# Conditioned transformer blocks over 32 sequences: three fp16 products in place of fp32 ones, fp16 queries and keys, P.V by eight heads

## The edit

Five weights (w1 and w3, the widening halves of the feed-forwards; q3, k3, v3) are scaled and split once, early in the run, into an fp16 high part and an fp16 rest. Their activations are copied from PSUM to fp16 by ScalarE, and VectorE writes the rest, PSUM less the high part, as fp16. A product is then high x high + high x rest + rest x high: three fp16 matmuls. LayerNorm gains and biases go into the weights and bias columns; the scale is undone in the GELU and in the scores' factor. Queries and keys of both layers become fp16 high parts (ScalarE) and rests (VectorE, from PSUM); the GpSimd subtractions and ScalarE's copies of high parts go. The stacked tiles are fp16. P.V, its copy, its transposes and its division run once for eight heads in a whole bank, with 12 flipped tiles in place of 6. The table of ticks is new.

```diff
-        Qs = [sb(f"Qs{i}", [128, 512], F32R) for i in range(2)]
-        Ks = [sb(f"Ks{i}", [128, 1024], F32R) for i in range(2)]
+        Qs = [sb(f"Qs{i}", [128, 512], FP16) for i in range(2)]
+        Ks = [sb(f"Ks{i}", [128, 1024], FP16) for i in range(2)]
-        PT = units_of("PT", 6)
+        PT = units_of("PT", 12)
...
-                    G.op.tensor_tensor(f32r(QU[x]), QU[x][:, :], QH[x][:, :], ALU.subtract).then_inc(g_q[x], 1)
...
+            def rest(x, ps, sem):
+                V.op.tensor_tensor(lo(x), ps[:, :], hi(x), ALU.subtract).then_inc(sem, 1)
...
+            def projected(t, x):
+                for n, U, a, v in (("q", QT[x], a_q[x], v_q[x]), ("k", KT[x], a_k[x], v_k[x])):
+                    for b in at(t, f"{n}{x}_lo"):
+                        V.wait_ge(a, 2 * b + 2)
+                        for m in range(2):
+                            V.op.scalar_tensor_tensor(out=half(lo(U), m), in0=half(front_bank(x, b), m), scalar=col(f"b{n}{x}", m),
+                                                      in1=half(hi(U), m), op0=ALU.add, op1=ALU.subtract).then_inc(v, 1)
...
-                        S.wait_ge(a, 3 * b + 2)
-                        S.op.activation(f32r(hi), U[:, :], ACT.Copy).then_inc(a, 1)
...
-                    to_cols(MB, bM, a_t2, lambda m: col("g2", m), lambda m: col("beta2", m))
+                    S.op.activation(hi(MB), bM[:, :], ACT.Copy).then_inc(a_t2, 1)
...
+            def split_T(ps, n, at_, x):
+                k0 = 512 * SPLITS[n].chunks
+                for m in range(2):
+                    for k in range(2):
+                        a = at_(m, k)
+                        h, l = WS[n][:, a:a + 128], WS[n][:, k0 + a:k0 + a + 128]
+                        for i, (w, v) in enumerate(((h, hi(x)), (h, lo(x)), (l, hi(x)))):
+                            last = T.op.matmul(half(ps, m), w, v[:, k * 256:k * 256 + 256], start=(k == 0 and i == 0),
+                                               stop=(k == 1 and i == 2))
...
-            def widen(ps, x, w, g):
-                for f in range(2):
-                    for d in range(2):
-                        c = w * 2048 + d * 1024 + (2 * g + f) * 128
-                        last = T.op.matmul(half(ps, f), Wf[:, c:c + 128], half(x, d), start=(d == 0), stop=(d == 1))
+            def widen(ps, x, n, g):
+                return split_T(ps, n, lambda f, d: d * 1024 + (2 * g + f) * 128, x)
...
-                    if u.n % 2 == 1:
-                        T.wait_ge(v_pvn, 2 * (J - 1) + 2)
+                    if u.n % 4 == 3:
+                        T.wait_ge(v_pvn, 3 * (G - 1) + 3)
...
-                    T.wait_ge(a_q[x], 3 * b + 2)
-                    lin_T(front_bank(x, b), f"k{x}", H).then_inc(p_k[x], 1)
+                    T.wait_ge(v_q[x], 2 * b + 2)
+                    linear(front_bank(x, b), "k", H).then_inc(p_k[x], 1)
```

More of the change, by code:

```diff
@@ L33 @@
 ROWS = {n: i for i, n in enumerate(("b_out", "bv1", "bo1", "b21", "bv3", "bo3", "b23"))}
-SQUARE = {n: 8192 + 512 * i for i, n in enumerate(("W_in", "W_out", "o1", "o3", "q1", "k1", "v1", "q3", "k3", "v3"))}
+SQUARE = {n: 4096 + 512 * i for i, n in enumerate(("W_in", "W_out", "o1", "o3", "q1", "k1", "v1"))}
+Split = namedtuple("Split", "chunks column gamma beta bias large least")
+SPLITS = {
+    "w1": Split(4, 0, "g2", "beta2", "bf1", 16384.0, 1.0e-30), "q3": Split(1, 11776, "ga1", "be1", "bq3", 128.0, 1.0e-9),
+    "k3": Split(1, 12288, "ga1", "be1", "bk3", 128.0, 1.0e-9), "v3": Split(1, 12800, "ga1", "be1", None, 16384.0, 1.0e-30),
+    "w3": Split(4, 4096, "ga2", "be2", "bf3", 16384.0, 1.0e-30),
+}
+ORDER = ("w1", "q3", "k3", "v3", "w3")
 PERIOD = 64
@@ L210, in units_of @@
             return [sb(f"{name}{i}", [128, 512]) for i in range(n)]
-        Wf = sb("Wf", [128, 4 * 2048 + len(SQUARE) * 512])
+        Wf = sb("Wf", [128, 4096 + len(SQUARE) * 512])
+        WS = {n: sb(f"WS_{n}", [128, f.chunks * 1024], FP16) for n, f in SPLITS.items()}
+        am, ws = sb("am", [128, 16]), sb("ws", [128, 4 * len(SPLITS)])
         ident = sb("ident", [128, 128])
@@ L227, in build @@
         BT = [sb(f"BT{i}", [128, 1024]) for i in range(4)]
-        Qs = [sb(f"Qs{i}", [128, 512], F32R) for i in range(2)]
-        Ks = [sb(f"Ks{i}", [128, 1024], F32R) for i in range(2)]
+        Qs = [sb(f"Qs{i}", [128, 512], FP16) for i in range(2)]
+        Ks = [sb(f"Ks{i}", [128, 1024], FP16) for i in range(2)]
+        QT, KT = ({x: sb(f"{n}{x}", [128, 1024], FP16) for x in (1, 3)} for n in ("QT", "KT"))
         PB = units_of("PB", 6)
-        PT = units_of("PT", 6)
+        PT = units_of("PT", 12)
         VW = {x: sb(f"VW{x}", [128, 2 * 16 * 32]) for x in (1, 3)}
-        ET = [sb(f"ET{i}", [128, 256]) for i in range(2)]
+        ET = sb("ET", [128, 512])
         mx = {x: sb(f"mx{x}", [128, 32]) for x in (1, 3)}
@@ L238, in build @@
         FY, MB, MC = XT, TN, AA[3]
-        QU, QH, KU, KH, CX = ({x: sb(f"{n}{x}", [128, 512]) for x in (1, 3)} for n in ("QU", "QH", "KU", "KH", "CX"))
+        CX = {x: sb(f"CX{x}", [128, 512]) for x in (1, 3)}
+        gain3 = sb("gain3", [128, 1])
         sm1, sm2, smx, smm, sme, sm3, smt = (sb(n, [128, 16]) for n in ("sm1", "sm2", "smx", "smm", "sme", "sm3", "smt"))
@@ L256, in build @@
         v_x1, g_x1, a_x1, p_t1, a_t1, a_m1, a_m3, a_m4 = sems("v_x1 g_x1 a_x1 p_t1 a_t1 a_m1 a_m3 a_m4")
-        p_q, a_q, g_q = ({x: sems(f"{n}{x}")[0] for x in (1, 3)} for n in ("p_q", "a_q", "g_q"))
-        p_k, a_k, g_k = ({x: sems(f"{n}{x}")[0] for x in (1, 3)} for n in ("p_k", "a_k", "g_k"))
+        p_q, a_q, v_q = ({x: sems(f"{n}{x}")[0] for x in (1, 3)} for n in ("p_q", "a_q", "v_q"))
+        p_k, a_k, v_k = ({x: sems(f"{n}{x}")[0] for x in (1, 3)} for n in ("p_k", "a_k", "v_k"))
         p_v, v_v = ({x: sems(f"{n}{x}")[0] for x in (1, 3)} for n in ("p_v", "v_v"))
@@ L316, in build, with hi, lo, parts_of @@
         th1, th2 = Y3[0][:, 288:416], Y3[0][:, 416:480]
-        sA1, sB1, sB2, sCE = PT[5], TN, CX[3], Y3[1]
+        sA1, sB1, sB2, sCE = PT[11], TN, CX[3], Y3[1]
         pi2 = math.pi / 2
+        def hi(t):
+            return t[:, :].bitcast(FP16)[:, 0:512]
+        def lo(t):
+            return t[:, :].bitcast(FP16)[:, 512:1024]
+        def parts_of(n):
+            if SPLITS[n].chunks == 1:
+                return [(0, 256 * d, 256, d) for d in range(2)]
+            return [(c, 0, 512, c // 2) for c in range(4)]
+        def before(n, count):
+            return sum(count(m) for m in ORDER[:ORDER.index(n)])
+        def made(n):
+            return before(n, lambda m: {"w1": 21, "q3": 18, "k3": 19, "v3": 18, "w3": 21}[m])
+        def found(n):
+            return made(n) + len(parts_of(n)) + (5 if n in ("q3", "k3") else 4)
+        def split_bank(n):
+            return bM if n == "w1" else bT_
+        def scale_of(n, k):
+            a = 4 * ORDER.index(n) + k
+            return ws[:, a:a + 1]
         def blocks(layer):
@@ L357, in flipped @@
         def flipped(D, h):
-            return PT[(2 * D + h) % 6]
+            return PT[(2 * D + h) % 12]
         def flipped_free(D):
-            return (D - 3) // 2 + 1
+            return (D - 6) // 4 + 1
         def loads():
@@ L422, in loads @@
                         J, j, x = u.D // 2, u.n // 2, u.layer
-                        S.wait_ge(g_q[x], u.b + 1)
-                        S.wait_ge(g_k[x], u.b + 1)
+                        S.wait_ge(v_q[x], 2 * u.b + 2)
+                        S.wait_ge(v_k[x], 2 * u.b + 2)
                         S.wait_ge(p_score, 4 * (J - 2) + 4)
                         S.wait_ge(g_zero, 4)
-                        Qb, Kb = f32(Qs[J % 2]), f32(Ks[J % 2])
+                        Qb, Kb = Qs[J % 2][:, :], Ks[J % 2][:, :]
                         r = slice(32 * j, 32 * j + 32)
-                        for c, src in enumerate((QH[x], QU[x], QH[x])):
-                            S.op.dma_start(Qb[32 * c:32 * c + 32, :], src[r, :]).then_inc(d_st[J % 2], 16)
-                        for c, src in enumerate((KH[x], KH[x], KU[x])):
+                        for c, a in enumerate((0, 512, 0)):
+                            S.op.dma_start(Qb[32 * c:32 * c + 32, :], QT[x][r, a:a + 512]).then_inc(d_st[J % 2], 16)
+                        for c, a in enumerate((0, 0, 512)):
                             for h in range(2):
@@ L434, in loads @@
                                 S.op.dma_start(q3(Kb)[p:p + 16, :, 256 * h:256 * h + 256],
-                                               q3(src[:, :])[s:s + 16, :, :]).then_inc(d_st[J % 2], 16)
+                                               q3(KT[x][s:s + 16, a:a + 512])).then_inc(d_st[J % 2], 16)
+                for n in ORDER:
+                    for b in at(t, f"split_{n}"):
+                        if b == 0:
+                            a = SPLITS[n].column
+                            S.wait_ge(p_set, 5)
+                            S.wait_ge(v_ws, made(n))
+                            S.wait_ge(p_ws, 3 * ORDER.index(n))
```

(248 more changed lines are left out.)

105 lines of the change are left out of this document (57 added, 48 removed), and 130 rows, old and new, of tables (OWN, P).

## What the kernel has to compute

```python
# L1 (and L3, with a causal mask, LayerNorm gains and a true GELU), 16 heads of 16
x = _ln(src) * (1.0 + scale) + shift
q, k, v = (heads(x @ W + b) for W, b in ((Wq, bq), (Wk, bk), (Wv, bv)))
p = softmax(q @ k.T / 4 + attention_bias)        # 256 x 256 a head
x = src + (p @ v) @ Wo + bo
h = gelu((_ln(x) * g2 + beta2) @ W1 + b1)        # 256 -> 1024
out = x + h @ W2 + b2                            # 1024 -> 256
```

## Baseline

| | |
|---|---|
| median of 3 runs (lowest to highest) | 2756.54 us (2752.57 to 2757.08) |
| profiled execution, its span | 2752.5 us, 2751.2 us |
| TensorE matmul busy | 2650.3 us (96%), 17512 matmuls |
| VectorE busy | 1891.2 us (69%) |
| ScalarE busy | 2112.9 us (77%) |
| GpSimd busy | 1535.2 us (56%) |
| mean granted TensorE clock | 0.99 of full speed |

### One profiled run, no edit

One profiled execution on the slowest core, in us unless ns is written; L12 is line 12 of the kernel. 1 busy time (PEld: TensorE's weight loads), 2 busy tenths in 40 slices (PEclk: granted clock), 3 DMA queues, 4 the chain that ended last, 5 costly groups with the idle time before them and its releaser, 6 DMA issues.

```text
span 2751.2 us, 54521 instructions
## 1 busy us (share of the span) xinstructions
PE 2650.3 (96%) x17512; PEld 2189.1 (80%) x17512; DVE 1891.2 (69%) x7157; ACT 2112.9 (77%) x4773; POOL 1535.2 (56%) x1486
## 2 busy tenths in 40 slices
PE   8889999999999999999999999999999999999987
PEld 7767788888888888888878888888888888887766
DVE  5567777766777766677776677777667777666642
ACT  1567778788887888878878888787888878888754
POOL 3565556565555665555656555566555556654421
PEclk8999999999999999999999999999999999999999
DMA  6433333443333344333334333333433333433211
GB/s 242 137 106 103 91 99 110 112 119 104 100 90 108 110 115 111 102 99 98 105 114 116 107 103 85 107 110 111 120 103 100 91 108 106 118 106 90 64 26 31
DMA packets 176506, 287.44 MB, mean 104 GB/s; under 512 B 45857, under 2 KB 99105, under 8 KB 175841
## 3 DMA queue, kind: packets, MB, share of 16 engines
q1 hardware_dynamic: 176224, 283.97, 36.8%
HBM read 174.64 MB, written 8.45 MB: 67 GB/s over the span
## 4 chain that ended last, share of the span: by engine, by line
PE 85%; DVE 4%; SPq 3%; ACT 3%; POOL 2%; issue 1%; DMA 1%; POOLq 0%; DVEq 0%; ACTq 0%
PE bank L1182 16%; PE bank L1175 15%; PE bank L1203 12%; PE bank L1160 10%; PE bank L1152 8%; PE bank L1220 8%; PE bank L1195 7%; PE bank L1167 3%; SPq L434 2%; PE bank L1317 2%; PE bank L1229 2%; SPq L430 1%; PE bank L1121 1%; DMA Ks<-KU 1%; ACT BB L1019 1%
## 5 line engine op out<-in xcount | busy, mean ns | idle before, releaser
L999 ACT ACTIVATE PB<-PB,mx 128x256 f32<-128x256 f32 (+1 forms) x2048 | 853.4, 474 | 19.2 <-DVE mx L796 18.3
L507 POOL TENSOR_TENSOR BT<-BT,MN 128x1024 f32<-128x1024 f32 x256 | 554.3, 2171 | 132.8 <-DMA BT<-in_bias 128.3
L796 DVE CUSTOM_DVE_ANT_0 PB<-bank,BT 128x256 f32<-128x256 f32 x1024 | 384.3, 418 | 182.5 <-PE bank L1195 166.1
L1175 PE MATMUL bank<-TN,Wf 128*128 128x256 f32 x2048 | 496.5, 385 | 9.7 <-ACT AA L1025 3.3
L1203 PE MATMUL bank<-ident,PB 128*128 128x128 f32 x3584 | 486.6, 274 | 8.6 <-ACT PT L1004 4.3
L1195 PE MATMUL bank<-Ks,Qs 96*128 96x512 f32 (+1 forms) x1024 | 464.1, 487 | 17.8 <-DMA Ks<-KU 15.9
L796 DVE CUSTOM_DVE_ANT_0 PB<-bank,caus 128x128 f32<-128x128 f32 (+1 forms) x1024 | 314.2, 352 | 234.0 <-PE bank L1195 233.8
L1203 PEld LDWEIGHTS bank<-ident,PB 128*128 128x128 f32 x3584 | 420.4, 142 | 55.5 <-ACT PB L999 10.8
L1175 PEld LDWEIGHTS bank<-TN,Wf 128*128 128x128 f32 x2048 | 376.7, 190 | 75.0 <-ACT AA L1025 12.1
L803 DVE COPY PT<-bank 128x512 f32<-128x512 f32 (+1 forms) x512 | 315.6, 616 | 125.3 <-PE bank L1203 119.5
L1004 ACT ACTIVATE PT<-bank 128x512 f32<-128x512 f32 (+1 forms) x512 | 272.9, 533 | 55.9 <-PE bank L1203 54.2
(11 more groups left out here) (213 smaller groups left out, 4647.1 us busy)
## 6 DMA issues: line engine op xcount, KB each, us to landing
BT<-in_bias SPq DMA_DIRECT2D x256, 512.0 KB, 3.8
Qs<-QH SPq DMA_DIRECT2D x512, 64.0 KB, 2.1
Ks<-KH SPq DMA_DIRECT2D x1024, 32.0 KB, 2.0
Qs<-QU SPq DMA_DIRECT2D x256, 64.0 KB, 2.1
Ks<-KU SPq DMA_DIRECT2D x512, 32.0 KB, 2.0
XT<-in_xT SPq DMA_DIRECT2D x32, 256.0 KB, 2.9
X<-in_x SPq DMA_DIRECT2D x32, 256.0 KB, 2.9
AB<-ada_rows SPq DMA_DIRECT2D x32, 256.0 KB, 4.2
```

The costliest lines, as they stand in the source:

```text
L507: G.op.tensor_tensor(v2(BT[k % 4]), v2(BT[k % 4]), MN[:, :].unsqueeze(1).broadcast_to([128, 2, 512]), ALU.add).then_inc(g_bt, 1)
L796: V.op.tensor_tensor_reduce(PB[(2 * D + q) % 6][:, h * 256:h * 256 + w], bS[q][:, h * w:h * w + w], plus, -1.0, 3.0e38, ALU.add, ALU.min, ...
L999: S.op.activation(o, o, ACT.Exp, scale=-1.0, bias=mx[u.layer][:, c:c + 1]).then_inc(a_exp, 1)
L1175: last = T.op.matmul(half(ps, f), Wf[:, c:c + 128], half(x, d), start=(d == 0), stop=(d == 1))
```

## On the chip

The edit saved 3.1% of the run time.

| | before | after |
|---|---|---|
| median (lowest to highest), 4 runs each | 2756.33 us (2752.57 to 2757.08) | 2668.2 us (2667.47 to 2670.77) |
| profiled execution, its span | 2752.5, 2751.2 us | 2670.8, 2669.4 us |
| TensorE matmul busy | 2650.3 us | 2510.5 us |
| VectorE busy | 1891.2 us | 2165.0 us |
| ScalarE busy | 2112.9 us | 2015.9 us |

The ratio is 0.9685 (95% interval 0.9668 to 0.9701): 87 us faster, where 366 were forecast. TensorE's busy time fell by 140 us, where 410 were forecast; the rest of the span, in which it was idle, came to 159 us, where 150 were. The first fence is from the page of the changed kernel: the chain that ended last.

The account below looks back on a forecast made before the run. The prediction took TensorE to bound the kernel: its busy time falls by likeliest 410 us, from 2650 to 2240, and 150 us idle beside it makes 2390 us, range 2290 to 2500.

Parts of the forecast that it names:

- TensorE bounds the kernel before: Steady stretch: TensorE busy 589 of 600 us, so what its queue saves should come off nearly one for one.
- the scores' term: Score matmuls: fp16 at 242 and 136 ns, not 504 and 382; at most 265 us saved, 190 if only streaming halves.
- The products' term: Weight products as three fp16 matmuls of 107 to 136 ns: widening saves 80 to 165 us, q3, k3, v3 25 to 60.
- The idle time beside TensorE, 150 us: Whole run: TensorE's idle time goes from 101 to 150 us, with rests in the chain and early weight preparation.
- VectorE's load, 2045 us: VectorE's busy time: about 2045 us, with 66 and 107 us of rests added and some reciprocals lost.
- Everything stays under TensorE: Other engines' busy times stay below TensorE's 2240 us, but VectorE comes within a tenth of it.
- The forecast direction: Whole kernel: faster by over 0.2%, chance 0.95.
- The rival in which an fp16 matmul costs as much as a float32 one (242 ns): 4224 products cost 1022 us, not 679, scores save nothing, kernel ends near 3,100 us; slower by over 0.2% had chance 0.04.

## Afterwards

### Why the prediction was wrong

**TensorE bounds the kernel before: right.** It held 85% of the chain that ended last, and with more matmuls put on it (every score issued twice) the kernel got slower by most of what they stream, 157 of 191 us at one column a cycle.

**The step that failed: the scores' term, "504 and 382 ns each; at 242 and 136 they take 221 us and not 485, at most 265 saved, and 190 if only the streaming halves".** It priced a float32r score at two cycles a column by its group's busy time. That time holds the overlap with the matmul ahead and the recorded length behind the next start, some 0.27 us at 512 columns that no other matmul waits for. Starts show the true price: in the kernel before, eight float32 matmuls and a 512-column score took 1.96 us, eight without it 1.73, so 0.23 us, about one column a cycle at 2.4 GHz (213 ns). With fp16 scores the same sequence took 1.94. With fp16 scores alone the old kernel gained 27 us (ratio 0.9902); with every float32r score issued twice it lost 157 us (ratio 1.0569), 153 ns a score and not the 373 that two cycles a column would make. There was no second cycle to save. This is the main cause of the miss: 190 to 265 us forecast, 27 measured. TensorE's busy time fell by 140 us and not by 410, and that difference, 270 us, is nearly the whole miss of 278.

The Trainium skill, "FP8 and Floating Point Precision", section TensorE Precision Notes, gives a true float32 product four passes through the array, and describes reduced-precision float32 as read and truncated. The trace agrees on the four: a float32 product of 256 columns is two matmuls whose starts lie 216 ns apart, 432 ns together, where one fp16 matmul of that width takes 109. If float32r is that reduced precision, it goes through once by the same measure: a score of 512 columns adds 0.23 us.

**The products' term: right in size on TensorE, not in full in the time.** Three fp16 matmuls in place of two float32 instructions were forecast to save 105 to 225 us, at 107 to 136 ns for each fp16 matmul. In the changed kernel fp16 matmuls of 256 columns start 109 ns apart, in the float32 product 216; 3 x 109 against 2 x 216 over 1408 products is 148 us. With these fp16 matmuls put into the old kernel beside fp16 scores and nothing else changed, 95 us came off (from ratio 0.9902 to 0.9558). TensorE's busy time fell by 140 us there, but its idle time rose from 104 to 152: it now arrived ahead of the DMA of stacked queries and keys (35.6 us of waits, 13.2 with fp16 scores alone) and ahead of ScalarE.

**The idle time beside TensorE, 150 us: near. VectorE's load, 2045 us: too low.** TensorE was idle for 159 us. The allowance was meant for the handoffs of the rests and for the early preparation of the weights; the old kernel with the fp16 matmuls alone, which has neither, already stood at 152, so the size is in part luck. VectorE was busy for 2165 us. Queries' and keys' rests took 477 ns and not 420 (15 us), the causal bias rose from 420 and 283 to 479 and 344 ns when its factor became a column (62 us, not foreseen), the operations of the stencil step took some 50 us more at their new ticks (not foreseen, and the cause isn't shown), and preparing the weights took some 40; other groups took less, which leaves 120 us above the forecast. "Everything stays under TensorE" holds for the busy times, but VectorE held 23% of the chain that ended last, where it had held 4%. With the rests narrowed to two columns the changed kernel took 2631 us (ratio 0.9555), 36 us less.

**The sum.** Against the kernel before: scores 27 us faster, products 95 us faster, rests 36 us slower (this one taken in the changed kernel); together 86 us faster, measured 87. What is left of the change, P.V by eight heads, the new ticks, the preparation of the weights and the moved copies, comes to about nothing together: the changed kernel with its rests narrowed and the old kernel with the fp16 matmuls alone both take 2631 us. They were not taken apart by runs, but the first and the last start of the stencil's matmuls, which every sample has, show that this nothing is a loss and a gain:

| | first start | last start |
|---|---|---|
| kernel before | 162.2 us | 2664.6 us |
| changed kernel | 191.2 us | 2587.6 us |
| changed kernel, rests narrowed | 186.8 us | 2547.1 us |
| old kernel, fp16 matmuls and scores alone | 161.2 us | 2547.8 us |

The changed kernel reaches the first sample's stencil 29 us later than the kernel before (191.2 against 162.2) and then needs 106 us less from there to the last sample's (2396 against 2502). Of the two kernels of 2631 us, the one with narrowed rests loses 26 us ahead of the first stencil and gains 26 behind it. The changed kernel prepares its weights in that early part, and its granted clock over the first 100 us was 0.78, against 0.90 in the kernel before; how much of the loss is the preparation and how much the new order isn't shown.

That ScalarE and GpSimd lost 97 and 149 us of work can't be told in the time.

**Which engine binds the changed kernel** has no single answer. Taking 153 us of TensorE's stream away from the changed kernel (the third product of each) gave 69 us, adding 98 us of VectorE work that nothing waits for cost 50, and taking 113 us from VectorE (the rests narrowed) gave 36. Each engine's time comes through by a third to a half. VectorE as the sole bound, and TensorE as the sole bound, are both ruled out.

**The forecast direction was right** for one of its two reasons: the products' shorter stream gave 95 us, the scores' only 27. The rival in which an fp16 matmul costs as much as a float32 one (242 ns) did not come: starts lie 109 ns apart, against 216.

### What to carry to other kernels

Price a matmul by the distance between starts around it, with it and without it, and never by its group's busy time or mean: the recorded length of a matmul overlaps the next one, and the groups summed to more than the engine's busy time (3210 against 2650 us). Here float32r to fp16 saved TensorE 0.02 us a score in most places and 0.11 behind sixteen matmuls of P.V; three fp16 matmuls in place of a float32 product save a quarter of its time (327 against 432 ns). When TensorE, busy for 98% of the steady stretch, gave up some 6% of its stream, a third of that was lost in waits for the others (95 of 148 us came off), so count a saving in full only where the next wait is far.

### What the runs showed of the hardware that was not expected

- A float32r matmul of 512 columns takes 0.23 us of TensorE's time, and the timeline puts its start under the float32 matmul ahead; an fp16 one takes 0.22. Behind sixteen matmuls of P.V the fp16 one was 0.11 us cheaper, and why isn't shown.
- VectorE's fused bias and minimum over 256 columns takes 420 ns with a constant factor and 479 with one from a column; ScalarE's GELU over 512 columns took 618 ns and takes 710 since its scale comes from a column.
- VectorE's additions on AA between SBUF tiles took 782 ns before and 1198 after at 508 columns, the same operation at another tick; what it met there isn't shown. All of VectorE's operations between SBUF tiles in the stencil together took some 50 us more.
